# Layer 0 of a graph-attention kernel: more blocks in rounded parts, a shorter float32 ring, two mask slots, and one mask piece moved between engines

### What is the reference?

```python
def layer0(h, adj, a):
    e = jax.nn.leaky_relu(h @ a[:d] + (h @ a[d:]).T, negative_slope=0.01)
    attention = jax.nn.softmax(jnp.where(adj > 0, e, NEG_BIG), axis=1)
    return attention @ h

x = _layernorm(x + layer0(x, adj, a0))
x = _layernorm(x + layer1(x, adj, w1, b1, a1))
x = _layernorm(x + layer2(x, adj, w2, b2, a2))
x = _layernorm(x + layer3(x, adj, w3, a3))
```

### What does the change do?

In layer 0 four blocks of eight, in the order float32, rounded, float32, rounded, go in rounded parts (512 of 1024 blocks over the layer, before 256). The ring of float32 weights has four slots instead of eight, that of the high and low parts four instead of two. VectorE compares one piece of four, and ScalarE makes the three others by sigmoid. ScalarE copies a transposed piece as 512 float32 elements a partition instead of 1024 uint16. During layer 0 the mask has two slots, used in turn; the two other parts of the later layers lie in `mask_b`, in space that layer 0's tiles used. The values of the blocks in rounded parts (32 instead of 16) are made by ScalarE and GpSimd at the start. The order of ScalarE's work is changed to fit.

```diff
@@ -13,13 +13,25 @@
 PCOLS = PB * P
 RING = 8
 SPLITS0 = 4
-HALVES0 = 2
+FULLS0 = 4
+HALVES0 = 4
+SLOTS0 = 2
+OCT = 8
+F8 = 4
+ORDER0 = [0, 4, 1, 5, 2, 6, 3, 7]
 QB = 4
 QUADS = PB // QB
+OCTS = PB // OCT
+S8 = OCT - F8
+PF = OCTS * F8
+PS = OCTS * S8
+THIRDS = [0, 2, 4, 6, 8]
+SIXTHS = [0, 2, 4, 6, 8]
 LAYERS = 4
 AHEAD = 1
 JOIN = 26
-COMPARED = 2
+OPENED = 2
+COMPARED = 1
 SQUASHED = TILES - COMPARED
...
-        mask = sb("mask", [P, PARTS, TILES * PCOLS], U8)
+        mask = sb("mask", [P, SLOTS0, TILES * PCOLS], U8)
...
-            full0 = sb("full0", [P, RING, W], F32, stack)
+            full0 = sb("full0", [P, FULLS0, W], F32, stack)
             split0 = sb("split0", [P, SPLITS0, W], F32, stack)
             high0 = sb("high0", [P, HALVES0, W], F32R, stack)
             low0 = sb("low0", [P, HALVES0, W], F32R, stack)
-            y0 = sb("y0", [P, 3 * NB // QB, D], F32, stack)
-            y0_r = sb("y0_r", [P, NB // QB, 2, D], F32R, stack)
-            y0_raw = sb("y0_raw", [P, QUADS, D], F32, stack)
+            y0 = sb("y0", [P, PARTS * PF, D], F32, stack)
+            y0_r = sb("y0_r", [P, PARTS * PS, 2, D], F32R, stack)
+            y0_raw = sb("y0_raw", [P, PS, D], F32, stack)
 
             arows[0] = sb("arows0", [P, 2, D], F32, stack)
             adj_in = sb("adj_in", [P, TILES, PCOLS], I32, stack)
             bytes_in = sb("bytes_in", [P, TILES, PCOLS], U8, stack)
+
+        mask_b = sb("mask_b", [P, PARTS - SLOTS0, TILES * PCOLS], U8)
...
+        def words_of(m):
+
+            return (mask[:, m, :] if m < SLOTS0 else mask_b[:, m - SLOTS0, :]).bitcast(I32)
+
+        def quads_of(l, m):
+
+            part = mask[:, m % SLOTS0, :] if l == 0 or m < SLOTS0 else mask_b[:, m - SLOTS0, :]
+            return part.rearrange("p (t c i b) -> p t c i b", t=TILES, c=QUADS, b=QB)
+
+        turned = mask[:, :, :].rearrange("p m (t w) -> p m t w", t=TILES).bitcast(F32)
...
+        def at0(c, b):
+
+            n = 2 * c + b
+            return OCT * (n // OCT) + ORDER0[n % OCT]
+
+        def is_split0(k):
+            return k % OCT >= F8
 
         def full0_of(m, k):
 
-            return 3 * (m * QUADS + k // QB) + k % QB
+            return m * PF + k // OCT * F8 + k % OCT
 
         def full0_count(s, f):
 
-            return s * 3 * PARTS * QUADS + f
-
...
                 if l == 1 and isinstance(s, int):
-                    sp.wait_ge(split0_made, split0_count(S - 1, QUADS * (m + 1)))
+                    if m < SLOTS0:
+                        sp.wait_ge(mask_saved[m + SLOTS0], 16 * S)
+                        sp.wait_ge(split0_made, split0_count(S - 1, PS * (m + SLOTS0 + 1)))
+                    else:
+                        sp.wait_ge(full0_free, FULLS0 + full0_count(S, 0))
+                        sp.wait_ge(split0_free, HALVES0 + split0_count(S, 0))
...
             def keep_piece(s, m, t):
                 n = (s * PARTS + m) * TILES + t
                 act.wait_ge(piece_turned, n + 1)
-                if t == 0 and not (isinstance(s, int) and s == 0):
-
-                    act.wait_ge(split0_made, split0_count(s - 1, QUADS * (m + 1)))
-                    act.wait_ge(mask_saved[m], 16 * s)
-                nc.scalar.activation(halves[:, m, t, :], ps[:, 4 + t % 2, :].bitcast(U16), ACT.Copy)\
+                if t == 0 and m >= SLOTS0:
+
+                    act.wait_ge(split0_made, split0_count(s, PS * (m - SLOTS0 + 1)))
+                    act.wait_ge(mask_saved[m - SLOTS0], 16 * (s + 1))
+                elif t == 0 and not (isinstance(s, int) and s == 0):
+
+                    act.wait_ge(split0_made, split0_count(s - 1, PS * (m + SLOTS0 + 1)))
+                    act.wait_ge(mask_saved[m + SLOTS0], 16 * s)
+                nc.scalar.activation(turned[:, m % SLOTS0, t, :], ps[:, 4 + t % 2, :], ACT.Copy)\
                     .then_inc(piece_kept, 1)
...
-                done = value0(m, QB * j + QB - 1, y0_raw[:, j, 0:DL])
+                for i in range(SIXTHS[j], SIXTHS[j + 1]):
+                    done = value0(m, OCT * (i // S8) + F8 + i % S8, y0_raw[:, i, 0:DL])
...
-            def high_weights0(s, m, c):
-
-                n = split0_of(m, c)
+            def high_weights0(s, m, j):
+
+                n = PS * m + j
                 act.wait_ge(split0_made, split0_count(s, n + 1))
 
                 act.wait_ge(split0_free, split0_count(s, n + 1))
@@ -737,32 +778,39 @@
             def superblock0(s, first, last):
 
                 if first:
-                    high_weights0(s, 0, 1)
+                    high_weights0(s, 0, 0)
                 for m in range(PARTS):
                     end = m == PARTS - 1
+
+                    def squash_next(t):
+                        if m + 2 < PARTS or not last:
+                            squash_piece(s if m + 2 < PARTS else s + 1, (m + 2) % PARTS, t)
+
                     if m == 0 and not first:
                         keep_sums(0, s - 1)
                     for t in range(TILES):
-                        if t in (1, 3):
-                            high_weights0(s, m, t + 2)
+                        if t:
+                            high_weights0(s, m, t)
                         if not end or not last:
                             keep_piece(s if not end else s + 1, (m + 1) % PARTS, t)
                         if first and not end:
                             if m == 0:
-                                for b in range(QB - 1):
-                                    k = QB * t + b
+                                for k in fulls_of(t):
                                     done = value0(1, k, y0[:, full0_of(1, k), 0:DL])
                                 done.then_inc(y0_more, 1)
                             raw_value0(m + 1, t)
-                    for t in range(COMPARED, TILES):
-                        if t == TILES - 1:
-                            high_weights0(s, m, CHUNKS - 1)
-                        if m + 2 < PARTS or not last:
-                            squash_piece(s if m + 2 < PARTS else s + 1, (m + 2) % PARTS, t)
+                        if t == 1:
+                            squash_next(1)
+                    high_weights0(s, m, 4)
+                    squash_next(2)
+                    high_weights0(s, m, 5)
+                    high_weights0(s, m, 6)
+                    squash_next(3)
+                    high_weights0(s, m, 7)
                     if m == 0 and not last:
                         high_diag(0, s + 1)
                     if not end or not last:
-                        high_weights0(s if not end else s + 1, (m + 1) % PARTS, 1)
+                        high_weights0(s if not end else s + 1, (m + 1) % PARTS, 0)
                     if m == 0 and not last:
                         low_diag(0, s + 1)
...
-                            if is_split0(c, b):
-                                n = split0_of(m, c)
-                                if first and c == 1:
+                            k = at0(c, b)
+                            if is_split0(k):
+                                n = split0_of(m, k)
+                                if first and n % PS == 0:
                                     pe.wait_ge(y0_low, m + 1)
                                 pe.wait_ge(high0_made, split0_count(s, n + 1))
                                 for part in range(2):
@@ -962,11 +1011,11 @@
                                               stop=False, skip_group_check=True)
                                 owed = n
                             else:
-                                f = full0_of(m, 2 * c + b)
+                                f = full0_of(m, k)
                                 pe.wait_ge(full0_made, full0_count(s, f + 1))
-                                pe.matmul(to, y0[:, f, :], full0[:, f % RING, :], start=opens and b == 0, stop=False,
+                                pe.matmul(to, y0[:, f, :], full0[:, f % FULLS0, :], start=opens and b == 0, stop=False,
                                           skip_group_check=True).then_inc(full0_free, 1)
-                                if owed is not None and b == 0:
+                                if owed is not None:
                                     low_pass(owed, False)
                                     owed = None
...
-                    k = 2 * c + b
+                    k = 2 * c + b if l else at0(c, b)
                     made = None
-                    if l == 0 and is_split0(c, b):
-                        n = split0_of(m, c)
+                    if l == 0 and is_split0(k):
+                        n = split0_of(m, k)
                         dve.wait_ge(low0_made, split0_count(s, n + 1))
                         to, made = split0[:, n % SPLITS0, :], split0_made
                     elif l == 0:
                         f = full0_of(m, k)
                         dve.wait_ge(full0_free, full0_count(s, f + 1))
-                        to, made = full0[:, f % RING, :], full0_made
```

(102 more changed lines are left out.)

### What did one profiled run look like?

How to read it: one execution, slowest core, us unless ns; L and a number is a source line. 1 busy time by engine, 2 the same in 40 slices (tenths; PEclk the granted TensorE clock), 3 DMA queues, 4 the chain that set the end, 5 groups by cost and what they waited for, 6 DMA issues and landing times.

```text
span 3247.6 us, 46968 instructions
## 1 busy us (share of the span) xinstructions
PE 3155.7 (97%) x11295; PEld 1982.6 (61%) x11295; DVE 3111.8 (96%) x6670; ACT 1643.6 (51%) x2733; POOL 1833.3 (56%) x1538
## 2 busy tenths in 40 slices
PE   7999999999998899999899999999999999999998
PEld 4555555555554688888566666666655565656665
DVE  8999999999998999999999999999999999999998
ACT  6777777777775400000554444444455444444543
POOL 2433433333343310011788878878888787787876
PEclk9999999999999899999999999999999999999999
DMA  8888888888886343434222222222212222222220
GB/s 318 334 344 342 333 342 341 337 349 333 335 349 241 110 152 138 162 140 151 76 90 94 84 81 97 81 95 87 81 72 81 84 94 84 81 97 80 86 83 33
DMA packets 87408, 559.50 MB, mean 172 GB/s; under 512 B 10384, under 2 KB 11536, under 8 KB 21776
## 3 DMA queue, kind: packets, MB, share of 16 engines
q1 hardware_dynamic: 75840, 541.10, 43.8%
q10 hardware_dynamic: 11472, 17.44, 1.4%
HBM read 474.62 MB, written 71.30 MB: 168 GB/s over the span
## 4 chain that ended last, share of the span: by engine, by line
PE 56%; issue 16%; POOL 13%; DVE 11%; ACT 3%; POOLq 0%; DMA 0%; DVEq 0%; ACTq 0%
PE ps L1024 14%; PE ps L1030 12%; PE ps L967 12%; POOL split_lo L432 9%; DVE split L1295 4%; PE ps L1010 3%; PE ps L1039 3%; PE ps L1040 3%; DVE full L1295 3%; POOL low L450 3%; PE ps L848 2%; PE ps L961 2%; PE ps L999 1%; PE ps L937 1%; ACT bytes_in L539 1%
## 5 line engine op out<-in xcount | busy, mean ns | idle before, releaser
L432 POOL TENSOR_TENSOR split_lo<-split,split_hi 128x512 fp32r<-128x512 f32 x1024 | 1291.7, 1295 | 284.2 <-ACT split_hi L787 279.6
L1295 DVE SCALAR_TENSOR_TENSOR full<-ps,ccol,mask 128x512 f32<-128x512 f32 x1792 | 1298.9, 742 | 26.0 <-PE ps L887 4.7
L1030 PE MATMUL ps<-full,y_full 128*128 128x512 f32 x2048 | 1050.2, 594 | 6.0 <-DVE full L1295 6.0
L787 ACT ACTIVATE split_hi<-split 128x512 fp32r<-128x512 f32 x1024 | 618.8, 628 | 690.9 <-DVE split L1295 658.3
L1295 DVE SCALAR_TENSOR_TENSOR split<-ps,ccol,mask 128x512 f32<-128x512 f32 x1280 | 946.9, 740 | 0.0
L1010 PE MATMUL ps<-split_lo,y_split_r 128*128 128x512 f32 x1024 | 790.1, 772 | 3.1 <-POOL split_lo L432 3.1
L967 PE MATMUL ps<-full,y 128*128 128x512 f32 x1536 | 764.0, 594 | 4.1 <-DVE full L1295 4.1
L450 POOL TENSOR_TENSOR low<-split,high 128x512 fp32r<-128x512 f32 x256 | 337.9, 1320 | 577.2 <-ACT high L734 577.2
L1024 PE MATMUL ps<-bits_r,y_r 128*128 128x512 f32 x2048 | 473.0, 392 | 9.3 <-POOL y_r L440 5.3
L1030 PEld LDWEIGHTS ps<-full,y_full 128*128 128x128 f32 x2048 | 382.8, 189 | 95.8 <-DVE full L1295 6.3
L1024 PEld LDWEIGHTS ps<-bits_r,y_r 128*128 128x128 f32 x2048 | 384.1, 189 | 91.7 <-POOL y_r L440 10.0
(11 more groups left out here) (142 smaller groups left out, 2531.5 us busy)
## 6 DMA issues: line engine op xcount, KB each, us to landing
adj_in<-in_adj_dram SPq DMA_DIRECT2D x256, 1024.0 KB, 6.8
mask<-mask_scratch SPq DMA_DIRECT2D x192, 1024.0 KB, 4.8
mask_scratch<-mask SPq DMA_DIRECT2D x64, 1024.0 KB, 4.2
X<-Xnew ACTq DMA_DIRECT2D x48, 256.0 KB, 4.1
X<-in_x_dram SPq DMA_DIRECT2D x4, 1024.0 KB, 11.6
out_dram<-Xnew ACTq DMA_DIRECT2D x16, 256.0 KB, 2.0
arows<-in_L_gnn_a_dram ACTq DMA_DIRECT2D x1, 128.0 KB, 6.0
W<-in_L_gnn_W_fc_dram ACTq DMA_DIRECT2D x1, 64.0 KB, 10.0
```

Source lines behind the costliest of these rows:

```text
L432: nc.gpsimd.tensor_tensor(split_lo[:, c % RING, :], split[:, c % RING, :], split_hi[:, c % RING, :].bitcast(F32), ALU.subtract).then_inc(l ...
L787: nc.scalar.activation(split_hi[:, c % RING, :], split[:, c % RING, :], ACT.Copy)\
L1030: pe.matmul(to, y_full[:, c, :], full[:, c % RING, :], start=opens, stop=False, skip_group_check=True).then_inc(full_free, 1)
L1295: done = nc.vector.scalar_tensor_tensor(weights, rows.rearrange("p (t i) -> p t i", t=TILES), ccols[l % 2][:, bass.ds(PB * m + c * 2 + b, ...
```

### What were the times without the change?

| | before |
| --- | --- |
| median of 3 runs | 3251.25 us (3247.9 to 3251.26) |
| the profiled execution: its time, its span | 3249.37 us, 3247.6 us |
| busy in the whole span: PE, DVE, ACT, POOL | 97%, 96%, 51%, 56% |
| busy from 500 to 600 us (layer 0): PE, DVE, ACT, POOL | 97.62, 97.83, 76.59, 39.49 us of 100 |
| DMA share and rate from 500 to 600 us | 0.87, 343 GB/s |
| granted TensorE clock from 500 to 600 us | 1.00 of full speed |

### Faster or slower?

The edit cost 10.9% of the run time.

| | before | after |
| --- | --- | --- |
| median | 3251.0 us (3247.9 to 3251.26) | 3600.93 us (3600.52 to 3611.77) |
| ratio, 95% interval | | 1.1087 (1.1065 to 1.1109) |
| span of the profiled execution | 3247.6 us | 3598.3 us |

The account below looks back on a forecast made before the run. In layer 0 the bound was to move from VectorE to ScalarE and TensorE, with three engines meeting at 57 to 60 us. At 60.2 us per superblock, 2.2 x 16 = 35 us less gave 3216 us, range 3192 to 3250.

Parts of the forecast that it names:

- the largest sum of work: ScalarE in layer 0, per superblock: 47.8 us now, plus 8.0 for mask pieces and 10.0 for high parts, less 6.2, gives 59.6.
- some waiting in ScalarE's fixed order: Layer 0: with this waiting allowed for, a superblock was taken as 60.2 us instead of 62.4, saving 35 us over 16.
- strongest way to be slower: ScalarE in layer 0: half its 14.6 us waiting stays atop 57.5 us work; 64.8 per superblock, 3289 in all; slower 0.12.
- the ring of four float32 plus four rounded slots still lets VectorE run eight blocks ahead: Weight slots in layer 0: despite the shorter float32 ring, VectorE keeps a lead of eight blocks; no time was attached.
- the prices: ScalarE in layer 0: forecast instruction times, such as a kept piece at 0.63 us, as long as a high part, instead of 1.02.
- a part of that not to arrive: VectorE in layer 0: some of the 5.8 us per superblock saved on comparisons is lost as GpSimd's low parts double; unsized.

### Why was the prediction wrong?

The prediction was 3216 us, 35 less than before; the kernel took 3600.93, 350 more, at a ratio of 1.1087 (1.1065 to 1.1109).

**The main cause: ScalarE and TensorE in lockstep.** A superblock has four parts. In each, ScalarE rounds the weights of the rounded blocks (their high parts) and copies four transposed pieces of the mask out of PSUM (it keeps them). ScalarE's new order puts the high part of block t directly ahead of keeping mask piece t. TensorE transposes piece t behind the passes of the rounded block t. So for three pieces of every part ScalarE rounds, waits for TensorE to multiply and transpose, keeps, and only then rounds the next block, for which TensorE has begun to wait. In the kernel before ScalarE was one rounded block ahead at that point. The numbers: with only ScalarE's high parts one place earlier the changed kernel took 3290.44 us; with only TensorE's transposes ahead of the rounded block, 3308.63; with both, 3248.25 us, a ratio of 0.9995 to the kernel before (0.9986 to 1.0005). The two edits add and remove no work, ring slot or buffer, and they give back all of the loss: the doubled low parts, the shorter float32 ring and the two mask slots are still there. The cause also works in the other kernel: the kernel before with its high parts one place later took 3477.31 us (one run) beside 3249.9. From 600 to 800 us ScalarE waited for transposes 21.5 us before the change and 53.4 after it; with both edits it was 1.8 in 200 us.

**The step that failed: "some waiting in ScalarE's fixed order", 60.2 us per superblock.** The prediction took the largest sum of work, 59.6 us on ScalarE, and added a little. It named ScalarE's waiting as its strongest way to be slower, with half of the present 14.6 us kept and 64.8 us per superblock, and gave slower a chance of 0.12. Measured: a superblock takes 84.1 us, in which ScalarE is busy for 56.3 (167.27 of 250 us) and waits for 27.8. The waiting was taken as a share of what had been there, while it is set by the new order: a cycle has its own period, whatever the engines' sums are. At full clock one round took 2.38 us for two blocks, and 4.28 us where a sigmoid stands in it. TensorE's work in it is about 2.0 us by the rows of the kernel before (0.86 for the float32 block, 0.70 for the rounded one, 0.44 for the transposes).

**The step that hid it: "the ring of four float32 plus four rounded slots still lets VectorE run eight blocks ahead".** VectorE did run ahead. Its slots for weights were full: in 200 us it waited 50.3 us for the slots of rounded blocks and 10.3 for the float32 ones, and ScalarE waited for no weights. But this lead ended at ScalarE. High and low parts had four slots as well, and ScalarE filled one only just before TensorE needed it. A ring gives a reserve only if the producer's program makes the next item before it waits for the consumer. GpSimd's doubled low parts, for which VectorE waited, were not the limit either: with both edits it makes as many, and VectorE's wait for them is 2.1 us of 200. The shorter float32 ring was no cause of its own of this size: a float32 ring of four in the kernel before costs 27 us (3276.7 us, one run).

**What was right: the prices.** ScalarE's work was put at 57.5 to 59.6 us per superblock and was 56.3; the kept piece was put at 0.63 us and takes 0.60. These prices decided nothing, since no engine was full.

**What was missed beyond the cycle.** With the cycle cut by both edits a superblock takes 62.0 us instead of 60.2, so the change as such brings nothing that can be measured. Part of it stands in VectorE's records. With GpSimd at 73% instead of 37%, the comparison takes 1631 ns instead of 1441, and the two row operations with both inputs in SBUF 786 instead of 492 and 738 instead of 582. Four of each in a superblock make 4 x (0.190 + 0.294 + 0.156) = 2.6 us, about half of the 5.8 that VectorE was to be spared. VectorE's work was forecast at about 57 us and is 59.0 (237.87 of 250 us). The weights, which read PSUM, stay at 739 to 746 ns in the kernels before, after and with both edits. The prediction expected "a part of that not to arrive" but set no price on it. This is read from records; no run took GpSimd's work away alone.

**The clock followed the waits, and cost a small part.** TensorE waited 3.43 us for a high part until 600.89 us, and from 601 to 607 us its granted clock was 0.50 of full speed, 1.2 GHz instead of 2.4. From 659.87 to 741.05 us the clock was 1.00 throughout. These are four parts in a row, as many as a superblock has, and they took 81.2 us: 18.8 of the 21.7 us that a superblock had lost, without any loss of clock. The lower clock thus adds some 3 us to a superblock and some 45 us of the 350, an estimate from these two lengths. In the kernel before with late high parts the clock was 1.00 in a stretch of 100 us and TensorE was still busy for only 84. The Trainium skill, TensorE: Matmul & The Clock Gate, Part 1, has this direction too: idling lowers the array's clock, sustained work brings it back. The trace agrees, with the clock at 1.00 again from 500 to 700 us in the kernel with both edits.

### What carries over to other kernels?

When a change reorders an engine's fixed program, don't only add up its work. Walk each pair of engines that feed each other, and count how many items the producer has made when it first waits for something that stands behind them in the consumer's program; if the answer is only the one just made, the two run in lockstep, and free slots between them don't help: here four slots for high parts didn't. In a profile of this kernel it looks like no engine above 85% in layer 0, and two waits that name each other: ScalarE's 53.4 us of 200 for transposes, TensorE's 30.5 for high parts. A third wait can be long without being a cause, as VectorE's 50.3 us for low parts was. Cutting either side of the cycle is cheap: making each high part one place earlier gave back 310 us here.

### What did the runs show of the hardware?

GpSimd and VectorE slowed each other's instructions down. In the kernel after, a comparison on VectorE was running when a low part was due on GpSimd, and this low part took 1.80 us; the next one, with no comparison beside it, took 1.29:

```profile
607.47 1.23 DVE L1138 TENSOR_SCALAR bytes_in<-adj_in 128x2048 uint8<-128x2048 int32 x1 [1.21 <-ACT mask L588]
```

```profile
608.03 1.80 POOL L485 TENSOR_TENSOR low<-split,high 128x512 fp32r<-128x512 f32 x1 [2.56 <-ACT high L775]
610.45 1.29 POOL L485 TENSOR_TENSOR low<-split,high 128x512 fp32r<-128x512 f32 x1 [0.62 <-ACT high L775]
```

The other way round, in the changed kernel with one high part in reserve, a 128x128 row operation of VectorE took 1.28 us beside a row of GpSimd's low parts, and 0.28 us while GpSimd was idle:

```profile
625.37 1.28 DVE L1150 SCALAR_TENSOR_TENSOR Z<-Xnew,arows 128x128 f32<-128x128 f32 x1
...
629.60 0.28 DVE L1150 SCALAR_TENSOR_TENSOR Z<-Xnew,arows 128x128 f32<-128x128 f32 x1
```

```profile
619.20 7.31 POOL L485 TENSOR_TENSOR low<-split,high 128x512 fp32r<-128x512 f32 x5 [2.41 <-ACT high L775]
626.92 2.58 POOL L485 TENSOR_TENSOR low<-split,high 128x512 fp32r<-128x512 f32 x2 [0.41 <-ACT high L775]
630.24 1.28 POOL L485 TENSOR_TENSOR low<-split,high 128x512 fp32r<-128x512 f32 x1 [0.75 <-ACT high L775]
```

The Trainium skill, SBUF — State Buffer, "SBUF: two separate sides", says that VectorE and GpSimd share one pair of ports under an exclusive lock, taken for a whole instruction, by VectorE when it runs in a two-port mode or, against GpSimd work that reads SBUF, has two inputs in SBUF. The records agree in kind: the row operation has two SBUF inputs and lost 1.00 us, and the weights, with one input in PSUM, kept their 740 ns. No run here isolates the ports.
